# Mixer beside the sort: the norms' statistics by centring products on TensorE and squares with an accumulator on ScalarE

### What does this kernel compute?

```python
def _ln_c(v, eps=1e-06):
    m = jnp.mean(v, axis=1, keepdims=True)
    s = jnp.var(v, axis=1, keepdims=True)
    return (v - m) / jnp.sqrt(s + eps)
def _ln_t(v, eps=1e-05):
    m = jnp.mean(v, axis=-1, keepdims=True)
    s = jnp.var(v, axis=-1, keepdims=True)
    return (v - m) / jnp.sqrt(s + eps)
...
x = x + conv_block(_ln_c(x))        # x is 64 images x 128 channels x 32 x 32, f32
t = _to_tokens(x)
t = t + moe_with_graph_attention(_ln_t(t))
x = _from_tokens(t, x)
```

### Which lines change?

In the mixer beside the sort alone, the four transposes that open a norm become four products with a matrix I - 1/128, so that the turned block comes out with the mean of each pixel taken off. ScalarE squares it with an accumulator, which gives the variance of each pixel; VectorE makes only the reciprocal of the root. The normalising activation has a scale and no shift. The last part of the second norm (transpose back, copy, rows, stores) is done a round later than before, the first norm is no longer behind the convolutions in TensorE's order, the input has three buffers instead of two, and there is one round more. Constants, buffers and stores follow suit. The diff, cut to its core (`sg2` is also made later in ScalarE's round):

```diff
@@ -450,6 +450,8 @@
                 v.wait_ge(S["par"], 16 * len(NAMES))
                 v.wait_ge(S["w"], 80)
 
+                v.wait_ge(S["ident"], 1)
+                go(v.tensor_scalar(n_.center[:, :], ident[:, :], -1.0 / C, None, ALU.add))
                 go(v.scalar_tensor_tensor(out=wabs[:, :], in0=w1f[:, :], scalar=-1.0, in1=w1f[:, :], op0=ALU.mult, op1=ALU.max))
                 go(v.reduce_sum(weight_sum[:, 0:1], wabs[:, :], axis=AX.X))
...
+        self.x = sb("x", [P, 3, PIX])
         self.xt1, self.xt2 = sb("xt1", [P, TOK]), sb("xt2", [P, TOK])
         self.sg1 = sb("sg1", [P, 2, self.H + 2, self.W + 2], BF16); self.sg2 = sb("sg2", [P, PIX], BF16)
         self.xn = sb("xn", [P, 2, PIX])
...
+    def last(self, j):
+
+        return 0 <= j < 2 * self.IMAGES
     def sync(self, sp, h):
-        S, s, p = self.S, h // 2, h % 2
-        if self.there(s, 2):
-            i, j = s - 2, 2 * (s - 2) + p
+        S, s, p, j = self.S, h // 2, h % 2, h - 5
+        if self.last(j):
+            q = j % 2
             sp.wait_ge(S["tn"], j + 1)
-            sp.dma_start(self.tables["norm"][i, :, p*TOK:(p+1)*TOK], self.tn[:, p, :]).then_inc(S["sn%d" % p], 16)
-            if j:
-                self.store_rows(sp, j - 1)
+            sp.dma_start(self.tables["norm"][j // 2, :, q*TOK:(q+1)*TOK], self.tn[:, q, :]).then_inc(S["sn%d" % q], 16)
+            sp.wait_ge(S["ag"], j + 1)
+            sp.dma_start(self.tables["rows"][j // 2][:, q*BLKS:(q+1)*BLKS, :], self.rw[:, q, :, :]).then_inc(S["sr%d" % q], 16)
         if p == 1 and self.there(s, 1):
             sp.wait_ge(S["xm"], s)
             sp.dma_start(self.tables["xmid"][s - 1, :, :], self.xm).then_inc(S["sx"], 16)
-            if s + 1 < self.IMAGES:
-                self.load(sp, s + 1)
...
     def turned(self, pe, out, src, signal):
         for b in range(BLKS):
             last = pe.transpose(out[:, b*P:(b+1)*P], src[:, b*P:(b+1)*P], self.n.ident[:, :])
+        last.then_inc(signal, 1)
+    def centered(self, pe, out, src, signal):
+
+        for b in range(BLKS):
+            last = pe.matmul(out[:, b*P:(b+1)*P], src[:, b*P:(b+1)*P], self.n.center[:, :], start=True, stop=True)
         last.then_inc(signal, 1)
     def make_rows(self, pe, j):
         pe.wait_ge(self.S["tn"], j + 1)
...
     def tensor(self, pe, h, u):
-        S, n, s, p = self.S, self.n, h // 2, h % 2
+        S, n, s, p, j = self.S, self.n, h // 2, h % 2, h - 5
         half = slice(p * TOK, (p + 1) * TOK)
-        j = 2 * (s - 2) + p
+        if self.there(s, 0):
+            pe.wait_ge(S["x%d" % (s % 3)], 16 * (s // 3 + 1))
+            need(pe, S["i1"], h)
+            self.centered(pe, self.ln1, self.x[:, s % 3, half], S["t1"])
+        if self.last(j):
+            pe.wait_ge(S["n3"], j + 1)
+            self.turned(pe, self.ln2, self.xt2[:, :], S["u3"])
         if p == 0 and self.there(s, 1):
             pe.wait_ge(S["g1"], 2 * s)
             need(pe, S["xm"], s - 1)
@@ -581,61 +591,33 @@
             for hf in range(2):
                 last = pe.matmul(self.conv[:, hf*TOK:(hf+1)*TOK], n.w2T[:, :], self.sg2[:, hf*TOK:(hf+1)*TOK], start=True, stop=True)
             last.then_inc(S["c2"], 1)
-        if self.there(s, 0):
-            pe.wait_ge(S["x%d" % (s % 2)], 16 * (s // 2 + 1))
-            need(pe, S["i1"], h)
-            self.turned(pe, self.ln1, self.x[:, s % 2, half], S["t1"])
+        u()
+        if self.last(j):
+            self.make_rows(pe, j)
+        u()
...
         if self.there(s, 2):
             pe.wait_ge(S["xm"], s - 1)
-            need(pe, S["ag"], j)
-            self.turned(pe, self.ln2, self.xm[:, half], S["t3"])
-        u()
-        u()
+            need(pe, S["ag"], h - 4)
+            self.centered(pe, self.ln2, self.xm[:, half], S["t3"])
         u()
         if self.there(s, 0):
             pe.wait_ge(S["n1"], h + 1)
             self.turned(pe, self.ln1, self.xt1[:, :], S["u1"])
-        if self.there(s, 2):
-            pe.wait_ge(S["n3"], j + 1)
-            self.turned(pe, self.ln2, self.xt2[:, :], S["u3"])
-        u()
-        if self.there(s, 2):
-            self.make_rows(pe, j)
-        u()
-
-    def moments(self, v, src, st, mv, s_t, s_s, s_b, s_d, s_r, m):
-        S = self.S
-        v.wait_ge(S[s_t], m + 1)
-        for b in range(BLKS):
-            last = v.bn_stats(st[:, b, :], src[:, b*P:(b+1)*P])
-        last.then_inc(S[s_s], 1)
-        v.wait_ge(S[s_s], m + 1)
-        need(v, S[s_d], m)
-        need(v, S[s_r], m)
-        v.sem_inc(S["hold"], 1)
-        for b in range(BLKS):
-            last = v.bn_aggr(mv[:, b, :], st[:, b, :])
-        last.then_inc(S[s_b], 1)
-    def scale_shift(self, v, sd, rs, nb, mv, s_d, s_rc, s_r, s_n, m):
-        S = self.S
-        v.wait_ge(S[s_d], m + 1)
-        need(v, S[s_n], m)
-        v.reciprocal(rs[:, :], sd[:, :]).then_inc(S[s_rc], 1)
-        v.wait_ge(S[s_rc], m + 1)
-        v.scalar_tensor_tensor(out=nb[:, :], in0=mv[:, :, 0], scalar=-1.0, in1=rs[:, :], op0=ALU.mult, op1=ALU.mult).then_inc(S[s_r], 1)
+        u()
+        u()
+
+    def slope(self, v, rs, sd, s_d, s_r, s_n, m):
+
+        v.wait_ge(self.S[s_d], m + 1)
+        need(v, self.S[s_n], m)
+        v.reciprocal(rs[:, :], sd[:, :]).then_inc(self.S[s_r], 1)
     def vector(self, v, h, u):
         S, n, s, p = self.S, self.n, h // 2, h % 2
-        j, mixes = 2 * (s - 2) + p, self.there(s, 1)
+        mixes = self.there(s, 1)
+        u()
         u()
         if self.there(s, 0):
-            self.moments(v, self.ln1, self.st1, self.mv1, "t1", "s1", "b1", "d1", "r1", h)
-        if self.there(s, 2):
-            self.moments(v, self.ln2, self.st3, self.mv3, "t3", "s3", "b3", "d3", "r3", j)
-        u()
-        if self.there(s, 0):
-            self.scale_shift(v, self.sd1, self.rs1, self.nb1, self.mv1, "d1", "rc1", "r1", "n1", h)
-        if self.there(s, 2):
-            self.scale_shift(v, self.sd3, self.rs3, self.nb3, self.mv3, "d3", "rc3", "r3", "n3", j)
+            self.slope(v, self.rs1, self.sd1, "d1", "r1", "n1", h)
         if mixes and p == 0:
             v.wait_ge(S["c1"], s)
             v.wait_ge(S["i1"], 2 * s)
...
@@ -655,15 +637,29 @@
             v.wait_ge(S["o2"], s)
             need(v, S["t3"], 2 * (s - 1))
             need(v, S["sx"], 16 * (s - 1))
-            v.scalar_tensor_tensor(out=self.xm, in0=self.conv, scalar=n.last_shift, in1=self.x[:, (s - 1) % 2, :], op0=ALU.add, op1=ALU.add).then_inc(S["xm"], 1)
-        u()
-
-    def normal(self, act, xt, src, rs, nb, s_r, s_u, s_n, m):
+            v.scalar_tensor_tensor(out=self.xm, in0=self.conv, scalar=n.last_shift, in1=self.x[:, (s - 1) % 3, :], op0=ALU.add, op1=ALU.add).then_inc(S["xm"], 1)
+        if self.there(s, 2):
+            self.slope(v, self.rs3, self.sd3, "d3", "r3", "n3", h - 4)
+        u()
+
+    def squares(self, act, var, xt, src, s_t, s_u, s_q, m):
+
+        S = self.S
+        act.wait_ge(S[s_t], m + 1)
+        need(act, S[s_u], m)
+        for b in range(BLKS):
+            last = act.activation(xt[:, b*P:(b+1)*P], src[:, b*P:(b+1)*P], ACT.Square, scale=P ** -0.5, accum_out=var[:, b:b+1])
+        last.then_inc(S[s_q], 1)
+    def root(self, act, sd, var, eps, s_q, s_r, s_d, m):
+        S = self.S
+        act.wait_ge(S[s_q], m + 1)
+        need(act, S[s_r], m)
+        act.activation(sd[:, :], var[:, :], ACT.Sqrt, bias=eps).then_inc(S[s_d], 1)
+    def normal(self, act, xt, src, rs, s_r, s_n, m):
         S = self.S
         act.wait_ge(S[s_r], m + 1)
-        need(act, S[s_u], m)
         for b in range(BLKS):
-            last = act.activation(xt[:, b*P:(b+1)*P], src[:, b*P:(b+1)*P], ACT.Identity, bias=nb[:, b:b+1], scale=rs[:, b:b+1])
+            last = act.activation(xt[:, b*P:(b+1)*P], src[:, b*P:(b+1)*P], ACT.Copy, scale=rs[:, b:b+1])
         last.then_inc(S[s_n], 1)
...
     def scalar(self, act, h, u):
-        S, n, s, p = self.S, self.n, h // 2, h % 2
-        j, mixes = 2 * (s - 2) + p, self.there(s, 1)
-        if 0 <= j - 1 < 2 * self.IMAGES:
-            self.keep_rows(act, j - 1)
+        S, n, s, p, j = self.S, self.n, h // 2, h % 2, h - 5
+        mixes = self.there(s, 1)
+        if self.last(j):
+            self.normal(act, self.xt2, self.ln2, self.rs3, "r3", "n3", j)
         u()
         if self.there(s, 0):
-            act.wait_ge(S["b1"], h + 1)
-            need(act, S["rc1"], h)
-            act.activation(self.sd1[:, :], self.mv1[:, :, 1], ACT.Sqrt, bias=n.eps[:, 0:1]).then_inc(S["d1"], 1)
-        if self.there(s, 2):
-            act.wait_ge(S["b3"], j + 1)
-            need(act, S["rc3"], j)
-            act.activation(self.sd3[:, :], self.mv3[:, :, 1], ACT.Sqrt, bias=n.eps[:, 1:2]).then_inc(S["d3"], 1)
-        u()
-        if self.there(s, 0):
-            self.normal(act, self.xt1, self.ln1, self.rs1, self.nb1, "r1", "u1", "n1", h)
-        if self.there(s, 2):
-            self.normal(act, self.xt2, self.ln2, self.rs3, self.nb3, "r3", "u3", "n3", j)
```

(64 more changed lines are left out.)

### What does the profiler show before the change?

One profiled execution on the slowest core, in us unless ns is written; L12 is line 12 of the kernel. 1 busy time (PEld: TensorE's weight loads), 2 busy tenths in 40 slices (PEclk: granted clock), 3 DMA queues, 4 the chain that ended last, 5 costly groups with the idle time before them and its releaser, 6 DMA issues. The chain is left out here.

```text
span 7611.0 us, 54722 instructions
## 1 busy us (share of the span) xinstructions
PE 3434.7 (45%) x14260; PEld 2193.8 (29%) x14323; DVE 3862.7 (51%) x8103; ACT 2132.9 (28%) x4225; POOL 4406.5 (58%) x4655
## 2 busy tenths in 40 slices
PE   1434444413343443555646554456465565000178
PEld 0223333312222222433434333222222222000067
DVE  8998888974444443233221122443333433783367
ACT  1323333313333332333433332222222222000022
POOL 0000000027777777777777777777777777777572
PEclk8556666655566655777878777788787777555589
DMA  1111111112222221222222222233232232111267
GB/s 56 43 36 36 37 43 36 34 54 52 64 60 55 60 60 47 69 66 72 75 60 82 63 71 64 83 90 95 76 100 86 88 90 84 25 18 18 94 217 250
DMA packets 316728, 534.01 MB, mean 70 GB/s; under 512 B 127374, under 2 KB 203965, under 8 KB 291229
## 3 DMA queue, kind: packets, MB, share of 16 engines
q1 hardware_dynamic: 168548, 471.31, 17.4%
q0 software_dynamic: 147904, 59.58, 6.7%
HBM read 299.94 MB, written 230.45 MB: 70 GB/s over the span
## 5 line engine op out<-in xcount | busy, mean ns | idle before, releaser
L1359 POOL DMA_INDIRECT e_got<-rows,e_index x4352 | 4137.5, 951 | 1326.9 <-issue 1326.9
L1430 DVE TENSOR_TENSOR e_adv<-e_got,e_near 128x256 f32<-128x256 f32 x68 | 53.7, 789 | 2129.9 <-DMA e_got<-rows,e_index 2024.4
L2152 PE MATMUL ex_banks<-ex_shared,w_w 128*128 128x512 f32 x1024 | 528.2, 641 | 623.3 <-ACT ex_shared L2165 621.3
L858 POOL DMA_DIRECT2D keys<-s_upper x1 | 0.6, 587 | 1375.9 <-DVEq L983 1375.9
L2108 PE MATMUL ex_banks<-w_w,ex_shared 128*128 128x128 f32 x4096 | 539.5, 288 | 434.3 <-ACT ex_shared L2127 434.0
L2108 PEld LDWEIGHTS ex_banks<-w_w,ex_shared 128*128 128x128 f32 x4096 | 525.5, 203 | 573.9 <-issue 537.4
L2138 PE MATMUL ex_banks<-ex_shared,w_w 128*128 128x512 f32 x1024 | 522.8, 636 | 162.7 <-DMA ex_shared<-norm 162.4
L1760 PE MATMUL ex_banks<-n_ident,ex_shared 128*128 128x128 f32 x1024 | 210.5, 373 | 768.8 <-ACT ex_shared L1876 570.6
L2096 PE MATMUL ex_banks<-ex_shared,w_w 128*128 128x512 f32 x1024 | 493.3, 605 | 61.5 <-DMA ex_shared<-norm 61.3
L2165 ACT ACTIVATE ex_shared<-ex_banks,w_b 128x512 f32<-128x512 f32 x512 | 321.9, 685 | 652.5 <-PE ex_banks L2138 652.2
L1377 ACT ACTIVATE e_index<-p_both 128x64 int32 (+1 forms) x68 | 17.3, 256 | 1641.8 <-DMA e_got<-rows,e_index 1638.1
(11 more groups left out here) (406 smaller groups left out, 6980.2 us busy)
## 6 DMA issues: line engine op xcount, KB each, us to landing
e_got<-rows,e_index POOLq DMA_INDIRECT x4352
kept<-ex_shared SPq DMA_DIRECT2D x64, 1024.0 KB, 4.5
ex_shared<-gate SPq DMA_DIRECT2D x64, 1024.0 KB
c_kept<-kept SPq DMA_DIRECT2D x55, 1024.0 KB, 8.0
sums<-e_out SPq DMA_DIRECT2D x68, 768.0 KB, 3.5
ex_shared<-norm SPq DMA_DIRECT2D x128, 256.0 KB
o_x<-in_x_dram SPq DMA_DIRECT2D x32, 512.0 KB, 4.1
mid<-o_xm SPq DMA_DIRECT2D x32, 512.0 KB, 2.8
```

Of the source, the lines that this page charges most:

```text
L1359: pool.indirect_dma_start(got[:, at % 2, c, :], None, rows_d, bass.IndirectOffsetOnAxis(ap=index[:, at % 2, c:c+1], axis=0)).then_inc(S["g ...
L2152: last = pe.matmul(self.y_ps, self.weights.w2[:, e, f, :], self.hh[:, e % 2 * HID + f, :], start=(f == 0), stop=(f == HID - 1))
```

### What were the times without the change?

| | before |
|---|---|
| time, median of 3 (range) | 7615.09 us (7604.95 to 7617.0) |
| profiled execution: time, span | 7612.8 us, 7611.0 us |
| busy in the span: PE, DVE, ACT, POOL | 3434.7, 3862.7, 2132.9, 4406.5 us |
| DVE busy in the window 60 to 400 us | 328.29 of 340 us |
| DVE busy in the window 1200 to 1660 us | 386.19 of 460 us |
| last step of the sort on the 128 x 4096 keys | ends at 1582.6 us |
| DVE's waits for ScalarE's copies in the sort's exchanges, 60 to 1600 us | 25.2 + 23.8 us, 24 times |
| a load of ScalarE's function table, after 1660 us | 1283 ns each |

### What happened to the run time?

The edit saved 2.6% of the run time.

The changed kernel takes 7413.3 us (median of 4 runs, 7407.3 to 7417.3) beside 7615.7 us for the kernel before: ratio 0.9737, 95% interval 0.972 to 0.9753. That is 202 us less, 2.6%. The profiled execution has a span of 7405.5 us beside 7611.0 us, 205.5 us less.

What follows compares the result with a forecast made beforehand. The prediction took VectorE to bound the kernel while the sort runs: 181 us of statistics removed plus 40 of old waits, less some 60 of new ones, is 160 us gained, giving 7455 us, range 7400 to 7545.

Steps and rivals of the forecast that it cites:

- VectorE sets the pace while the sort runs: Sort stage: VectorE busy 350 of 400 us from 800 to 1200 us; work leaving it brings the sort's end forward.
- 181 us for this: Statistics taken off VectorE in the sort: 111.6 us of moments, 49.0 of aggregates and 20.7 of shifts, together 181 us.
- VectorE would wait for the 3x3 convolution: Even rounds: convolution ends about 12 us after the last reciprocal; VectorE waits up to 2.6 us in 32 rounds, 40-80 us.
- three gaps of 1.4 steps of 2.28 us: Even rounds: VectorE needs the convolution after three gaps of about 1.4 half steps of 2.28 us, given as 9.4 us.
- Exchanges of the sort behind the convolution would wait longer: Sort exchanges standing behind the convolution wait longer too; no separate size given.
- 60 us for all new waits: VectorE during the sort: some 60 us of new waits, taken off the gain.
- Nothing counted for TensorE: Products with the centring matrix replace transposes of the same shape, so no cost was counted on TensorE.
- Forty us of VectorE's old waits would be saved: VectorE's 52.6 us wait for the first transposes goes; 40 us of old waits counted as gain.
- The squares take 250 to 330 us on ScalarE: 512 Squares of 128x128 with accumulator add 250 to 330 us; ScalarE busy some 12 us of a 19 us round.
- The way to slower: Two function table loads per norm (Square, Sqrt) put 5.1 us into every round; 256 us lost, 7690 us; slower 0.06.

### Why was the prediction right, and where a step was not?

The forecast was 7455 us with 7400 to 7545 as the range, and the kernel takes 7413.3 us beside 7615.7 before. The main cause of the 202 us is the 173 us of work that left VectorE, the engine that the sort keeps busy. That step was right; several terms around it were not, and two of the errors hid each other.

- **VectorE sets the pace while the sort runs, so work taken off it shortens the kernel: right, and it is the main cause.** The statistics were 173.2 us of VectorE's busy time up to the end of the sort (1374.2 us before, 1201.0 after). With the moments, the aggregates and a small product like the shift put back on VectorE and all else left as changed, the kernel took 7606.6 us, 193 us more than the changed one. With the new arithmetic alone, in the old order of work, it took 7412.1 us, the whole gain. The forecast had 181 us for this, the sum of the busy columns of three groups of rows, 8 us too many. A busy column leaves out overlap inside its group, but not overlap with other groups: in the kernel before, moments began at 705.63 us while the aggregates that began at 705.33 lasted to 705.71.
- **VectorE would wait for the 3x3 convolution, now behind a centring and a transpose on TensorE, for 40 to 80 us: wrong, it was 0.6 us.** The forecast took the mean row of a product, 508 ns, times 18 and had 9.1 us. That is how long one product is in flight; the products are pipelined. The same row had the right figure: 192.6 us over 32 convolutions is 6.0 us each. After the change they follow each other by 0.43 us at granted clock 0.50 (1.2 GHz) and by some 0.21 at 1.00 (2.4 GHz), and the 18 take 4.1 to 6.5 us (the trace from 495 to 900 us). One began 2.3 us after the last reciprocal and ended 1.2 us before VectorE asked for it, 9.1 us after that reciprocal. The forecast had 9.4 us for this stretch; its three gaps of 1.4 steps of 2.28 us make 9.6, which changes little. The Trainium skill, "TensorE: Matmul & The Clock Gate", section "Wait — 56ns, not 53.3ns?", gives 426.7 ns from start to start for 512 columns at 1.2 GHz and 215.7 ns at 2.4; the 0.43 us of this trace agree with the first, and the 0.21 us of the last ten products of that convolution, at granted clock 1.00, with the second.
- **Exchanges of the sort behind the convolution would wait longer: right, but given no size of their own.** VectorE's waits in the exchanges went from 49.0 to 112.3 us, up by 63.3. With only 2 of the convolution's 18 products they were 83.8 us and the kernel took 26 us less; with the squares left out they were 97.0 us and it took 12 us less. With the new arithmetic in the old order they were 65.2 us. So 16.2 us of the 63.3 came with the arithmetic and 47.1 with the new order, and the convolution accounts for some 28.5. What the rest stands behind was not taken apart. The forecast's 60 us for all new waits is near the 65.9 measured (63.3 in the exchanges, 2.0 for the roots that ScalarE takes, 0.6 for the convolution), but by luck: it was worked out from the wait for the convolution.
- **Nothing counted for TensorE, as the centring products have the shape of the transposes: wrong, at no cost that shows.** Each product is two rows where a transpose was one, and TensorE was busy with them for 227.0 us where the transposes took 105.7. These products stand ahead of the sort's transposes in TensorE's order, so they may be part of the 63.3 us; no run took them apart. With them in the old order the whole gain was there.
- **Forty us of VectorE's old waits would be saved: mis-sized.** The 52.6 us for the first transposes went, and 22.3 us between moments and aggregates and 4.4 us ahead of the shifts, which the forecast did not count, and 9.9 us of waits for ScalarE's Relu results. That is 89.2 us. Less the 65.9 us of new waits, VectorE's idle time should fall by 23.3 us; it fell by 25.3.
- **The squares take 250 to 330 us on ScalarE, which still has room: right in kind, mis-sized.** ScalarE is busy for 92.7 us more in all, 579.9 of 1324.1 us up to the end of the sort; that is some 8.4 us a round where the forecast had 12. Square with the read of its accumulator adds 131.7 us (579.9 us less 448.2 without them), 257 ns for each of 512, because the 289 and 221 ns rows of a pair overlap; and the normalising activation without a shift fell from 468 to 371 ns. The Trainium skill, "ScalarE: Activation LUTs", section "What ACT_TABLE_LOAD costs", has an ACTIVATE with immediate scale and bias at 186 ns plus 0.833 ns an element and some 93 ns for each pointer operand. By an estimate from these figures, 128 elements take 293, 386 and 479 ns with none, one and two; this trace agrees within 4%, with 289, 371 and 468.
- **The way to slower, two loads of ScalarE's function table in every norm: did not happen.** No load of a table stands between Square, Sqrt and Copy in the trace.

In sum: 173.2 us of work and 25.3 us of idle time off VectorE are the 198.5 us by which the sort ends earlier; with 7.0 us after it these are the 205.5 us of the spans. The forecast's 160 us were 181 of work plus 40 of old waits less 60 of new ones. The traces show 173 of work plus 89 of old waits less 66 of new ones, 2 us of idle time that no wait names, and 7 after the sort. So what the forecast missed is almost all in the old waits, 49 us too few; the wait for the convolution that never came was made up for by the longer waits in the exchanges. The 7 us after the sort are no more than the spread of the runs (7407.3 to 7417.3 us) and have no cause shown.

### What carries over to other kernels?

Where one engine runs the long work and a side task in one program, a side operation can cost its whole time on that engine even when nobody waits for its result: here 172 us of statistics put back with no reader cost 193 us. ScalarE, which took them over, is still busy for less than half of the stage. The test is to put the work back with no reader. Take the length of a run of pipelined instructions from their count and busy sum (or from starts in the timeline), not from the mean row. Count the rows that an operation makes before calling it free because its shape is the same: here the centring products made twice as many as the transposes. And undo a reordering alone before crediting it: without the new order VectorE waited 36.0 us for the roots instead of 2.4 and 65.2 us in the exchanges instead of 112.3, and the time was the same.

### What did the runs show of the hardware?

- The read of ScalarE's accumulator is an instruction of its own, 221 ns in the rows, but a Square of 128 x 128 with its read starts only 0.25 us after the pair before it: four pairs began at 561.17, 561.42, 561.67 and 561.92 us.
- An f32 product of a 128 x 128 block with the centring matrix is two MATMUL rows, a transpose of such a block is one. Four products took 2.05 us at granted clock 0.50 (from 576.24 us) and 1.06 us at 1.00 (from 521.54 us); four transposes took 1.12 us at 0.50 (from 561.35 us).
- Less work on TensorE went with a lower granted clock in one pair of runs. With 16 of 18 products gone, TensorE was busy for 601.0 of 1298.8 us of the stage and was granted 0.60 of full speed on average; with all of them 702.3 of 1324.1 us and 0.66. The busy share alone does not order the runs: the kernel before was busy for 640.5 of 1522.6 us and was granted 0.63.
- A norm's statistics of 512 pixels on VectorE take 0.88 us for four moments and 0.38 us for four aggregates, with about 0.17 us between them when the aggregates follow directly.
